# Writing out the sixteen turns of a two-layer graph kernel on every engine, in place of a loop over pairs of turns

## The diff under test

The helper `turns` writes out sixteen calls of the same `turn`, on all five engines, with a turn number that is a Python integer. Every wait value and every address becomes a constant. The work, its order on each engine and the semaphores stay as they are.

```diff
-        def turns(eng, body, last):
-
-            body(Turn(0, 0))
-            body(Turn(0, 1))
-            with eng.Fori(1, ST // 2 - 1) as it:
-                body(Turn(it, 0))
-                body(Turn(it, 1))
-            body(Turn(ST // 2 - 1, 0))
-            last(Turn(ST // 2 - 1, 1))
+        def turns(body):
+
+            for k in range(ST):
+                body(Turn(0, k))
...
-            turns(sp, turn, turn)
+            turns(turn)
...
-            turns(pool, turn, turn)
+            turns(turn)
...
-            turns(act, turn, turn)
+            turns(turn)
...
-            turns(dve, turn, turn)
+            turns(turn)
...
-            turns(pe, turn, turn)
+            turns(turn)
```

## The computation

```python
h = maximum(layernorm(x), 0)
att = (h @ W1.T + b1) @ (h @ W2.T + b2).T / 28       # 64 x 64 per graph
dia, prior = softmax(att on edges), softmax(6 * adj on edges)
F = softmax(dia * prior on edges)
A = softmax(att off edges)
g1 = F @ h @ W3.T + b3
x = x + g1 + A @ g1 @ W4.T + b4

h = maximum(layernorm(x), 0)
x = x + adj @ (h @ Wadj.T + badj) / deg + adj.T @ (h @ Wrev.T + brev) / rdeg + h @ Wself.T + bself
      + (rows that hang on deg and rdeg alone)
```

## The kernel as it stood

| what | value |
|---|---|
| time, median of 3 (lowest to highest) | 783.37 us (781.17 to 783.62) |
| the profiled execution's own time, its span | 782.64 us, 780.8 us |
| TensorE matmul busy | 741.1 us, 95% |
| VectorE, ScalarE, GpSimd busy | 621.2 us (80%), 365.1 us (47%), 254.5 us (33%) |
| mean granted clock of TensorE | 0.989 of full speed |
| chain that ended last: PE, DVE, issue | 60%, 27%, 8% |
| the two instructions of L843 together in turn 14, with no GpSimd work beside them | 0.84 us |

### Its profile

The page is one execution under the profiler, slowest core; times in us unless marked ns, Lnnn a source line. Parts: engine busy times, 40 slices in busy tenths (PEclk is TensorE's granted clock), DMA queues, the critical chain, the costliest instruction groups (busy, mean ns, idle before and its releaser), DMA issues.

```text
span 780.8 us, 17479 instructions
## 1 busy us (share of the span) xinstructions
PE 741.1 (95%) x6461; PEld 455.3 (58%) x6461; DVE 621.2 (80%) x1524; ACT 365.1 (47%) x645; POOL 254.5 (33%) x269
## 2 busy tenths in 40 slices
PE   8887999999999999999999999999999999999888
PEld 5454655656566565655656555665656556565545
DVE  6887969788696978879697886969788796978654
ACT  5654446364444536444454644455464445544230
POOL 2331422416142331615233151523316152333010
PEclk9989999999999999999999999999999999999989
DMA  9613223435232343423134342322434332232121
GB/s 321 177 42 75 51 80 75 130 75 126 53 84 71 74 128 74 128 58 92 53 72 128 74 128 58 92 66 61 126 74 128 70 81 63 62 88 43 41 41 40
DMA packets 123758, 68.31 MB, mean 87 GB/s; under 512 B 99408, under 2 KB 120400, under 8 KB 123728
## 3 DMA queue, kind: packets, MB, share of 16 engines
q1 hardware_dynamic: 123728, 67.91, 34.5%
HBM read 30.93 MB, written 12.58 MB: 56 GB/s over the span
## 4 chain that ended last, share of the span: by engine, by line
PE 60%; DVE 27%; issue 8%; ACT 3%; POOL 1%; DMA 1%; DVEq 1%; POOLq 0%; ACTq 0%
PE bank L1104 46%; PE bank L1177 5%; PE bank L1200 4%; DVE st L737 4%; DVE yz_lo L902 3%; DVE Fn L858 2%; DVE An L843 2%; PE bank L1215 2%; DVE a L820 1%; DVE amax L822 1%; PE bank L1150 1%; DVE a L816 1%; ACT h2n L604 1%; DVE x L891 1%; DVE esum L830 1%
## 5 line engine op out<-in xcount | busy, mean ns | idle before, releaser
L487 POOL TENSOR_TENSOR rstd<-ve,minus_half 128x1 f32<-128x1 f32 (+1 forms) x80 | 69.3, 866 | 356.0 <-DVE ve L800 271.2
L604 ACT ACTIVATE h2n<-x,nmr,rstd 128x384 f16<-128x384 f32 x64 | 45.1, 704 | 133.0 <-DVE nmr L805 132.9
L1177 PE MATMUL bank<-WselfT_hi,h2Tp 128*128 128x384 f16 x384 | 101.9, 327 | 0.0
L498 POOL TENSOR_TENSOR hn<-h,hn 128x384 f16<-128x384 f32 x60 | 62.7, 1073 | 90.3 <-ACT hn L567 90.3
L1104 PE MATMUL bank<-hTp,G_hi 128*128 128x512 f16 x288 | 86.5, 382 | 1.1 <-DVE hTp L755 1.1
L792 DVE SCALAR_TENSOR_TENSOR x<-bank,down,x 128x384 f32<-128x384 f32 x64 | 39.3, 614 | 52.1 <-PE bank L1104 52.0
L669 ACT ACTIVATE yz_hi<-bank 128x256 f16<-128x256 f32 (+1 forms) x128 | 51.9, 488 | 58.5 <-PE bank L1215 58.5
L650 ACT ACTIVATE yz_hi<-bank 128x512 f16<-128x512 f32 x96 | 48.9, 614 | 51.9 <-PE bank L1200 51.9
L1104 PE MATMUL bank<-WadjT_hi,yz_hi 128*128 128x384 f16 x192 | 63.7, 332 | 9.9 <-DVE yz_lo L902 5.1
L507 POOL TENSOR_TENSOR x<-xin,bias 128x384 f32<-128x384 f32 x64 | 66.2, 1064 | 12.1 <-ACT bias L726 12.1
L896 DVE SCALAR_TENSOR_TENSOR yz_lo<-bank,yz_hi 128x512 f16<-128x512 f32 x96 | 59.0, 681 | 13.0 <-ACT yz_hi L650 13.0
(11 more groups left out here) (174 smaller groups left out, 1693.6 us busy)
## 6 DMA issues: line engine op xcount, KB each, us to landing
xin<-in_x SPq DMA_DIRECT2D x16, 768.0 KB, 4.6
out<-x SPq DMA_DIRECT2D x64, 192.0 KB, 2.0
adj_l<-in_adj_lay SPq DMA_DIRECT2D x32, 256.0 KB, 3.9
adj_n<-in_adj_nat SPq DMA_DIRECT2D x32, 128.0 KB, 2.4
w1s<-in_w SPq DMA_DIRECT2D x3, 576.0 KB, 11.7
x<-in_w SPq DMA_DIRECT2D x3, 384.0 KB, 5.3
h2n<-in_w SPq DMA_DIRECT2D x1, 576.0 KB, 7.5
yz_lo<-in_w SPq DMA_DIRECT2D x1, 576.0 KB, 8.3
```

What stands on the lines that cost most here:

```text
L487: nc.gpsimd.tensor_tensor(rstd[:, ln, part], ve[:, ln, part], minus_half[:, part], ALU.pow).then_inc(signal, 1)
L498: nc.gpsimd.tensor_tensor(hn[:, t.par, i, 1], h0[:, i], hn[:, t.par, i, 0], ALU.subtract).then_inc(g_h_lo, 1)
L604: nc.scalar.activation(h2n[:, i, 0], x1[:, t.par, i], ACT.Relu, bias=nmr[:, 1, i:i + 1], scale=rstd[:, 1, i:i + 1]).then_inc(s_h2_hi, 1)
L1177: last = nc.tensor.matmul(ps(B_SELF[i], D), lhsT, rhs, start=False, stop=(k == len(g) - 1))
```

## On the chip

Change in run time: -0.62%.

The kernel with all sixteen turns written out takes 777.68 us (median of 5 runs, 775.98 to 778.48) against 783.08 us (5 runs, 781.17 to 783.62): a ratio of 0.9938, with a 95% interval from 0.9917 to 0.9959. It is faster by 0.6%, or 5.4 us (by the interval from 3.2 to 6.5 us). The profiled execution took 775.98 us, its span is 774.2 us.

What follows compares the result with a forecast made beforehand. TensorE, busy 95% of the span, plus its wait for VectorE's softmax chain was taken to set each turn. Healing six slow turns saves 6 x 1.04 = 6.2 us: 783.37 - 6.2 = 777.2 us, between 775.0 and 783.5.

Steps and rivals of the forecast that it cites:

- Turn 1 as the measure of written-out code: Turn 1, already written out before the loop, does a loop turn's work in 44.86 us, showing what written-out code takes.
- The slow turn as a meeting with GpSimd: Softmax stretch of first turns: most of the 1.04 us is VectorE's L843 and GpSimd's L498 slowing each other.
- Register arithmetic as the source of the slip: VectorE, head of a loop pass: register arithmetic delays issue by about 0.1 us; with constants the slip goes.
- All six slow turns healed: First turns of the six loop passes: all become like turn 1, saving 6 x 1.04 = 6.2 us.
- Waits at register values and jumps as free: Second turn of a loop pass: 44.87 us against turn 1's 44.86 us, so register waits and jump back cost nothing.
- The strongest way to the slower side: L843's 0.09 us lead over L498 lost in seven odd turns, even ones unhealed: 790.7 us; slower by over 0.3%: chance 0.09.
- The other way named: Instruction fetch of a longer program would also slow the kernel; no separate size; slower by over 0.3%: chance 0.09.
- Another cause, such as which buffer a turn uses: Slow first turns not caused by registers: nothing changes; within 0.3% had chance 0.15.

## Review

### Why the prediction was right

The prediction was 777.2 us in a range from 775.0 to 783.5 us; the kernel takes 777.68 us. It expected 6.2 us less and 5.4 us were measured, with 6.2 us inside the interval (3.2 to 6.5 us); in the stretch of turns 1 to 14, which leaves start and end out, it is 6.11 us.

**The main cause.** In the kernel before, in each of six loop passes, VectorE's program computed products of the loop register between the instructions of the softmax stretch of the pass's first turn. That let VectorE slip by 0.22 us, of which GpSimd shared 0.10 us, so that its off-edge weights (two instructions on 64x256 elements) started 0.03 us behind GpSimd's low-half subtraction and not 0.09 us ahead of it (0.28 us behind in the first pass, where a pause of VectorE came on top). Whoever comes second waits: the pair took 2.22 us in place of 1.46 us (1.96 us in the first pass), and the turn 45.91 us in place of 44.87 us. Written out, all these turns take 44.87 us, and 6 x 1.04 = 6.2 us are gone.

- **Turn 1 as the measure of written-out code.** The sum rested on turn 1 of the kernel before, written out and doing the work of the loop's turns, in 44.86 us. Held: of the twelve former loop turns eleven take 44.86 to 44.88 us, and one takes 44.97 us. The stretch of turns 1 to 14 fell by 6.11 us.
- **The slow turn as a meeting with GpSimd.** The prediction put most of the 1.04 us down to the two engines slowing each other, and asked whether one or both of VectorE's instructions meet GpSimd. Shown: with the loop and its register work untouched and GpSimd's subtraction moved 0.15 us later by one tiny instruction, the slow turns took 45.11 us, and the kernel 779.97 us against 783.43 us. So 0.80 us of the 1.04 us are the meeting and 0.24 us the register work itself. In a fast turn one of the two instructions waits (they take 0.41 and 1.05 us), in a slow turn both do (1.16 and 1.04 us). Shown from the other side too: in the written-out kernel, with a needless sum of 0.26 or of 0.46 us ahead of the off-edge weights in six turns, these turns took 45.81 us in both cases, and the kernels 782.90 and 783.03 us, the time of the loop. The Trainium skill, page "SBUF — State Buffer", section "SBUF: two separate sides", says that the two engines share a pair of SBUF ports under an exclusive lock: whichever of a VectorE instruction with two SBUF inputs and a GpSimd instruction that reads SBUF starts first has it for the whole instruction, and the other is fully blocked. The traces agree: the pair of instructions ended at the same 35.87 us of the turn whether it started at 33.80 or 34.00 us, and the first of the two took no more than 0.41 us when it began 0.06 us ahead.
- **Register arithmetic as the source of the slip.** Held for five of the six slow turns, with two corrections. The prediction spoke of arithmetic at the head of a pass; it is products that stand at their first use, in the middle of the turn. And VectorE slips by 0.22 us, not by about 0.1 us: it lost 0.10 us ahead of the variance step, which GpSimd shared through the exponential, and 0.12 us ahead of the second residual sum of the tile, which it did not share and which decided the order. With the loop kept on every engine and these products moved to where VectorE idles, the kernel took 779.48 us against 783.43 us, and five of six slow turns took 44.86 or 44.87 us.
- **All six slow turns healed.** The prediction's 6 x 1.04 us took this for granted if the register work went, and for the first pass that was luck. There VectorE also pauses by about 0.25 us at a fixed place of its program; with the products moved and the loop kept the pause stayed, VectorE came 0.06 us behind GpSimd, and that turn took 45.81 us. Written out, the pauses fall on other turns: one of 0.35 us costs nothing and one costs 0.10 us. In another written-out kernel, with a sum of 192 elements more in six turns, one cost its whole 0.35 us. Had one of them fallen just ahead of the off-edge weights, it would have made a slow turn, about 0.94 us; that is an estimate from the kernels with the sum.
- **Waits at register values and jumps as free.** Held. The kernel with the products moved had more such waits and the same jumps. And with VectorE alone put back to the loop the kernel took 783.63 us, so that nothing came from the other four engines.
- **The strongest way to the slower side**, that the thin margin of 0.09 us is lost in other turns too, did not happen: it is 0.08 or 0.09 us in each of turns 1 to 13. It stays thin. By the price measured here, 0.94 us a turn, a new slip of VectorE behind GpSimd in seven turns would cost 6.6 us, more than the change has gained; that is an estimate. The other way named, the supply of instructions in a longer program, may be what the pauses above are; on the path they cost 0.10 us here.
- **Another cause, such as which buffer a turn uses**, would have left the time as it was. It fell with the change, as even and odd turns are now alike.

What stays open: what makes VectorE pause at these places of its program, and how the 0.22 us of the slip divide among the three products.

### What to carry to other kernels

If some turns of a loop are written out and do the same work as the loop's, compare their lengths, and compare the turns of one pass with each other: the difference is what the loop costs, and it is known before anything is built. A loop that costs time need not be unrolled; look for where the register products are computed, since a wait in an idle place that names the same value moves them there (here 783.43 us fell to 779.48 us with the loop kept). And where two engines that get in each other's way start within 0.1 us of each other, a small delay can be worth many times its size (0.12 us between the two cost 0.80 us a turn here): read who starts first in the fast and in the slow turns.

### What the runs showed of the hardware

- VectorE and GpSimd instructions that read two inputs in SBUF block each other by whole instructions. Starting 0.03, 0.17 or 0.37 us behind GpSimd, VectorE's pair ended 2.24 or 2.25 us after GpSimd's start each time; starting 0.09 us ahead, it ended 1.38 us after it. Each VectorE instruction that waited ended 0.27 to 0.29 us behind one of GpSimd's.
- Three memsets of one column on VectorE behind a longer instruction cost 0.03 us together, and a sum over 192 elements 0.26 us.
- VectorE paused by 0.35 us ahead of the 576th, 1,088th and 1,600th of its recorded instructions (waits and register work included) in written-out programs, and in the first pass alone, ahead of the 448th, in four programs with a loop, whichever instruction stood there.
- More work made a kernel faster: one GpSimd instruction of 0.19 us in six turns, and in another kernel three waits for values long reached, took 3.5 and 4.0 us off.
